# Block copies moved between probing passes, threshold formulas written with roots, and one read-out moved inside the last selection, in a top-p graph-mixing kernel

## The chip, the cores and the metric

The kernel runs on one core of a Trainium2 chip. The core has five engines that run their own instruction streams and meet at semaphores: TensorE (PE, with its weight loads as PEld), VectorE (DVE), ScalarE (ACT), GpSimd (POOL) and SyncE (SP), which only issues DMAs here. The metric is the device time of one execution in microseconds (us), as the median of the runs.

## The reference, cut to what matters

The input is 4096 nodes with 128 features and a dense 4096 x 4096 weight matrix `adj`. Two steps are done. In each, a 4096 x 4096 softmax is cut to the largest entries of each row whose sum reaches 0.9 (top-p), and both the cut softmax and the row-normalised `adj` mix the node features.

```
for n in range(STEPS):                      # STEPS = 2
    A = _top_p_attention(Xa, W1, W2, W3)    # probs * mask, rows normalised
    Xf = R @ Xf                             # R = (adj + I) / row sum
    Xa = A @ Xa
    Z = Z + Xf @ U1[n].T + Xa @ U2[n].T
...
q = X @ W1.T @ W2.T ; k = X @ W3.T
probs = softmax(q @ k.T)
keep_sorted = cumsum(sorted) - sorted < TOP_P     # TOP_P = 0.9
```

A layer norm stands ahead of the two steps and another behind them, and the input is added at the end. No full sort is done by the kernel: for each row it looks for the threshold below which 0.1 of the row's mass lies.

## The kernel before, in words

The 4096 rows are 32 tiles of 128 rows, and the kernel works on pairs of tiles: 16 pairs in each of the 2 steps. A row of logits (4096 wide) lies in one of six buffers `e`.

For one pair of tiles the work runs as follows.

- PE makes the logits in eight chunks of 1024 columns (`logits`, L934 and L935), and DVE moves each from PSUM to `e` (`evacuate`, L573) and keeps the lowest value.
- ACT takes the exponential in place (`exp`, L411), one pass of 4096 columns for each tile.
- POOL computes a first guess t0 of the threshold (`first_threshold`, L245 to L251, seven small instructions in a row for each tile). The last of them releases ACT.
- ACT probes each tile with t0: one pass that counts (`below`, L420) and one that sums the shortfall (`shortfall`, L428). From these POOL computes t1 (`second_threshold`, L269 to L280), ACT probes each tile once more with t1 (L420), and POOL computes from all of it an upper end `hi` for a window (`after_second`, L289 to L305, and `window_top`, L312 to L329).
- DVE keeps only the values below `hi` (`window`, L594, two halves of 2048 columns for each tile, each followed by eight MAX8 at L597), searches the largest of these for the exact threshold (`window_search`, L609 to L633), and sets the entries below it to zero (`masked_tile`, L766, 4096 columns). Where the window missed the threshold in one of the 128 rows, a loop (`retry`, L686 to L717) takes a new window and searches again for the whole tile.
- PE transposes the masked tile in blocks of four 128 x 128 squares (L975), sixteen blocks for a pair, through the two PSUM buffers `aux`. ACT copies each block to one of six buffers `pt` (L446, the "block copies"), and PE multiplies it with the features (`attend`, L989, into `pv`). PE also multiplies `adj` with the features (`propagate`, L953 and L960, into `sacc`) between these.
- DVE reads the row sums of `pv` (`attended`, L729 in step 0, L731 and L738 in step 1) and of `sacc` (`scaled`, L749). In step 0 ACT then scales the rows of `pv` (L490), which frees `pv` for the next pair.

The stages of neighbouring pairs overlap: in slot p, ACT and POOL probe pair p+1, DVE takes the window of pair p, ACT and PE copy and multiply pair p-1. The order on every engine is written out by hand: `slot` in the ACT part says how many block copies stand between which passes (`transposed(n)`), `slot` in the DVE part says where the window, the search and the read-outs stand, and POOL does pair after pair, one instruction at a time with a drain behind each (`op`). An engine never overtakes in its own list. In the last pair of a step DVE finishes tile 0 wholly (window, search, mask) before it starts tile 1, and reads pair 14's product (`attended`) after both.

Between the two steps PE, ACT and DVE project the new features anew (setup), and at the end ACT and DVE normalise (`final_normal`, L506, and `normed`). In the last slot of step 1 ACT's copies stand in twos, each two but the first followed by a `final_normal`.

## Time and profile before

| | before |
|---|---|
| median of 3 runs | 1903.39 us (1903.31 to 1904.09) |
| the profiled execution | 1903.88 us, span 1902.1 us |
| DVE | 1606.9 us busy (84%), 3665 instructions |
| PE | 1559.0 us busy (82%), 11874 matmuls |
| ACT | 1326.8 us busy (70%), 1288 instructions |
| POOL | 1229.8 us busy (65%), 2194 instructions |
| DMA | 144.02 MB, 76 GB/s over the span |
| chain that ended last | POOLq 34%, issue 26%, DVE 21%, PE 8% |
| ACT block copies, L446 | 512 of 595 ns |
| DVE mask, L766 | 65 of 4486 ns (64 tiles and one retry) |
| mean granted TensorE clock | 0.934 of full speed |

No engine is busy throughout. DVE is the busiest and the chain of waits runs for a third of the time through POOL's queue, whose instructions are tiny. A mean over the kernel says little; the work repeats with a period of some 52 us per pair, and one period of each step has to be read in order of time. "Idle before" in square brackets is the time in which the engine stood still ahead of that row, with what released it.

### The profile page before, as it was taken

To read this page: it belongs to the slowest core of one execution; us is meant where nothing else is said; L and a number is where in the kernel's file an instruction comes from. 1 tells how busy PE (TensorE), PEld (TensorE's weight loads), DVE (VectorE), ACT (ScalarE), POOL (GpSimd) and SP (SyncE) were. 2 spreads that over 40 slices of the span, in tenths; PEclk is the share of its full clock that TensorE was granted. 3 is DMA by queue.
4 is the path that set the end of the run, shared out by engine and by line. 5 is a ranking of instruction groups with operands and counts; after the bars stand their busy time and mean duration, and the time that the engine had idled before them with its cause. 6 is when DMAs were issued, how large, how long until landed. Compare 5 with 4: busy or idle time off the path is not lost.

```text
span 1902.1 us, 36660 instructions
## 1 busy us (share of the span) xinstructions
PE 1559.0 (82%) x11874; PEld 1378.6 (72%) x11874; DVE 1606.9 (84%) x3665; ACT 1326.8 (70%) x1288; POOL 1229.8 (65%) x2194
## 2 busy tenths in 40 slices
PE   5749888888588888898599888898888888889864
PEld 2448877877477787788568777787777777778764
DVE  6489888888889888886747998999999999899977
ACT  5858778777487777777257777777777777678823
POOL 2477776677457677666006777777777777777753
PEclk8879999999799999998799999999999999999987
DMA  2322222222122222222001422322222222222221
GB/s 63 89 72 88 84 76 77 81 82 84 56 71 77 81 80 84 87 88 67 21 1 35 148 83 75 90 82 72 81 83 84 84 84 82 70 90 85 80 68 45
DMA packets 158447, 144.02 MB, mean 76 GB/s; under 512 B 16752, under 2 KB 157168, under 8 KB 158192
## 3 DMA queue, kind: packets, MB, share of 16 engines
q1 hardware_dynamic: 158192, 141.17, 25.1%
q8 instruction: 93, 1.52, 0.3%
q14 instruction: 162, 1.33, 0.2%
HBM read 139.00 MB, written 2.10 MB: 74 GB/s over the span
## 4 chain that ended last, share of the span: by engine, by line
POOLq 34%; issue 26%; DVE 21%; PE 8%; DVEq 8%; POOL 2%; SPq 0%; DMA 0%; ACT 0%; ACTq 0%
POOLq L206 32%; DVE cand L597 8%; DVE win L594 7%; DVEq L665 3%; PE lg L934 2%; PE sacc L953 2%; PE lg L935 2%; DVE cand L624 2%; DVEq L642 2%; DVE top L613 1%; DVEq L598 1%; PE aux L975 1%; DVEq L614 1%; DVE e L766 1%; POOLq L252 1%
## 5 line engine op out<-in xcount | busy, mean ns | idle before, releaser
L420 ACT ACTIVATE junk<-e,stats 128x4096 uint8<-128x4096 f32 x128 | 474.9, 3710 | 120.6 <-POOL stats L251 72.0
L446 ACT ACTIVATE pt<-aux 128x512 f32<-128x512 f32 x512 | 283.7, 595 | 293.8 <-PE aux L975 269.5
L975 PE MATMUL aux<-ident,e 128*128 128x128 f32 x2048 | 326.3, 288 | 173.2 <-ACT pt L446 137.3
L975 PEld LDWEIGHTS aux<-ident,e 128*128 128x128 f32 x2048 | 251.3, 148 | 206.0 <-issue 97.1
L573 DVE TENSOR_SCALAR_CACHE_REDUCE e<-lg 128x1024 f32<-128x1024 f32 x256 | 309.0, 1224 | 67.4 <-PE lg L935 60.4
L597 DVE MAX8 cand<-win 128x8 f32<-128x256 f32 x1040 | 352.7, 411 | 10.0 <-issue 0.4
L594 DVE SCALAR_TENSOR_TENSOR win<-e,stats 128x2048 f32<-128x2048 f32 x128 | 301.5, 2355 | 64.7 <-POOL stats L329 56.3
L953 PE MATMUL sacc<-hE,s_ring 128*128 128x129 f32 x2048 | 295.1, 284 | 37.0 <-DVE xf L756 32.5
L953 PEld LDWEIGHTS sacc<-hE,s_ring 128*128 128x128 f32 x2048 | 271.4, 199 | 49.3 <-DVE xf L756 32.7
L989 PE MATMUL pv<-hE,pt 128*128 128x129 f32 x2048 | 283.7, 284 | 20.0 <-ACT xaE L490 20.0
L766 DVE SCALAR_TENSOR_TENSOR e<-e,sm 128x4096 f32<-128x4096 f32 x65 | 291.6, 4486 | 3.4 <-issue 0.8
L953 PE MATMUL sacc<-xf,s_ring 128*128 128x128 f32 x2048 | 284.2, 277 | 7.5 <-DMA s_ring<-in_adj_t 4.1
L989 PE MATMUL pv<-xaE,pt 128*128 128x129 f32 x2048 | 273.0, 276 | 18.6 <-DVE hE L738 18.4
L989 PEld LDWEIGHTS pv<-hE,pt 128*128 128x128 f32 x2048 | 262.9, 200 | 24.7 <-ACT xaE L490 22.7
L953 PEld LDWEIGHTS sacc<-xf,s_ring 128*128 128x128 f32 x2048 | 259.8, 192 | 19.6 <-DMA s_ring<-in_adj_t 7.7
L989 PEld LDWEIGHTS pv<-xaE,pt 128*128 128x128 f32 x2048 | 251.5, 193 | 23.3 <-DVE hE L738 21.4
L934 PE MATMUL lg<-k_hi,q 128*128 128x512 f16 x512 | 205.6, 402 | 51.2 <-DVE e L573 50.7
L428 ACT ACTIVATE junk<-e,stats 128x4096 uint8<-128x4096 f32 x64 | 237.4, 3710 | 0.7
L411 ACT ACTIVATE e<-e,stats 128x4096 f32<-128x4096 f32 x64 | 236.6, 3698 | 0.0
L935 PE MATMUL lg<-k_lo,q 128*128 128x512 f16 x512 | 204.0, 398 | 0.0
L245 POOL TENSOR_SCALAR stats<-stats 128x1 f32<-128x1 f32 x64 | 47.8, 747 | 196.6 <-ACT e L411 188.6
L934 PEld LDWEIGHTS lg<-k_hi,q 128*128 128x128 f16 x512 | 52.4, 102 | 99.6 <-DVE e L573 61.0
(178 smaller groups left out, 1987.1 us busy)
## 6 DMA issues: line engine op xcount, KB each, us to landing
s_ring<-in_adj_t SPq DMA_DIRECT2D x1024, 128.0 KB, 2.1
e<-in_x SPq DMA_DIRECT2D x4, 512.0 KB, 6.2
out<-e SPq DMA_DIRECT2D x8, 256.0 KB, 2.3
win<-in_u_t SPq DMA_DIRECT2D x4, 64.0 KB, 1.9
ident<-in_ident SPq DMA_DIRECT2D x1, 64.0 KB, 5.8
w<-in_w_tt SPq DMA_DIRECT2D x1, 64.0 KB, 3.7
k_hi<-in_gain SPq DMA_DIRECT2D x1, 64.0 KB, 9.2
k_hi<-in_shift SPq DMA_DIRECT2D x1, 64.0 KB, 5.3
```

Source lines behind the costliest of these rows:

```text
L206: pool.drain()
L420: a_(junk[:], ring(s, t)[:], ACT.Sign, bias=m[f"t{n}"][:, v:v + 1], scale=-1.0, accum_out=m[f"g{n}"][:, v:v + 1]).then_inc((g0_ready, g1_r ...
L446: a_(pt[idx % NPT][:], aux[i % 2][:], ACT.Copy).then_inc(tiles_copied, 1)
L573: v_.tensor_scalar(ring(s, 2 * pr + v)[:, CH * c:CH * (c + 1)], lg[n % 2][:], -LS, None, ALU.mult, ALU.min, accum_out=mx[:, i:i + 1]).then ...
L594: op(v_.scalar_tensor_tensor(win[:], buf[:, cols], hi[:, v:v + 1], buf[:, cols], ALU.is_lt, ALU.mult, accum_out=lh[:, NWC * v + c:NWC * v ...
L597: v_.max(c3[:, v, WC // SEG * c + sg, :], win[:, SEG * sg:SEG * (sg + 1)])
L766: return v_.scalar_tensor_tensor(buf[:], buf[:], TS[:, v:v + 1], buf[:], ALU.is_ge, ALU.mult)
L934: mm(o, q, k_hi[:, cols], start=True, stop=False)
L935: last = mm(o, q, k_lo[:, cols], start=False, stop=True)
L953: last = mm(sacc[:, DE * m:DE * m + w], s_ring[n % AB][:, 256 * j + P * m:256 * j + P * (m + 1)], src_f[s][:, t * fw[s]:t * fw[s] + w], st ...
L975: last = tr(aux[q % 2][:, P * m:P * (m + 1)], buf[:, P * t:P * (t + 1)], ident[:])
L989: last = mm(pv[:, DE * v:DE * v + D + 1], buf[:, P * j:P * (j + 1)], row_tile(srcE[s], t, D + 1), start=t == 0, stop=t == T - 1)
```

## The change

It has three parts, all of them in the instructions' order and in POOL's arithmetic.

1. ACT: in each slot four block copies (before: two) stand between the second exponential and the first probing pass, and none (before: two) between the last two probing passes. The sixteen copies stay sixteen.
2. POOL: the threshold formulas work with the root of t1/t0. `second_threshold` raises to half the exponent, clips the root and multiplies it in twice; `after_first` computes 2/t0 and, in step 0, the product of slope and t0; `after_second` and `window_top` use the root and its inverse. In exact arithmetic the results are the same.
3. DVE: in the last pair of each step `attended` of pair 14 stands between the two halves of tile 1's window, and no longer after tile 1's mask.

```
                     exp(s, p + 1, 1)
-                    transposed(2)
+                    transposed(4)
                     below(s, p + 1, 0, 0)
...
                 op(ts(m["d"], m["z"], TAIL, None, ALU.mult))
-                op(ts(m["slope"], m["sig"], -SLOPE[s][0] * ZROOT, None, ALU.mult))
+                op(ts(m["slope"], m["sig"], -0.5 * SLOPE[s][0] * ZROOT, None, ALU.mult))
                 if SLOPE[s][1]:
-                    op(ts(m["bend"], m["sig"], -2.0 * SLOPE[s][1] * ZROOT, None, ALU.mult))
+                    op(ts(m["bend"], m["sig"], -SLOPE[s][1] * ZROOT, None, ALU.mult))
+                else:
+                    op(tt(m["rise"], m["slope"], m["t0"], ALU.mult))
                 op(tt(m["rd"], m["d"], NEG1.broadcast_to([P, 2]), ALU.pow))
+                op(ts(m["it0"], m["t0"], 0.5, None, ALU.mult))
+                op(tt(m["it0"], m["it0"], NEG1.broadcast_to([P, 2]), ALU.pow))
...
-                op(ts(a, a, 0.25, 4.0, ALU.max, ALU.min))
-                ts(t1, a, t0, None, ALU.mult).then_inc(t1_ready, 1)
+                op(ts(root, a, 0.5, 2.0, ALU.max, ALU.min))
+                ts(t1, root, t0, root, ALU.mult, ALU.mult).then_inc(t1_ready, 1)
...
+                if SLOPE[s][1]:
+                    op(tt(rise, m["slope"], m["t0"], ALU.mult))
                 op(ts(a, l0, 1e-9, None, ALU.max))
                 op(tt(a, a, neg1, ALU.pow))
-                op(tt(a, a, t0, ALU.mult))
-                op(tt(a, a, m["slope"], ALU.mult))
-                op(ts(a, a, -2.0 * WEIGHT, 4.0 * WEIGHT, ALU.mult, ALU.min))
+                op(tt(a, a, rise, ALU.mult))
+                op(ts(a, a, -2.0 * WEIGHT, 2.0 * WEIGHT, ALU.mult, ALU.min))
                 op(ts(rise, a, 2.0 * WEIGHT, None, ALU.mult))
                 op(tt(a, a, a, ALU.mult))
-                op(tt(b, t0, t1, ALU.mult))
-                op(tt(b, b, half, ALU.pow))
-                op(ts(mid, b, 0.5, None, ALU.mult))
-                op(tt(b, mid, neg1, ALU.pow))
-                op(tt(gap, t1, t0, ALU.subtract))
-                op(tt(gap, gap, b, ALU.mult))
+                op(tt(iroot, root, neg1, ALU.pow))
+                op(tt(gap, root, iroot, ALU.subtract))
                 op(tt(b, gap, gap, ALU.mult))
                 op(tt(sq, a, b, ALU.add))
-                op(tt(m["rt"], t1, neg1, ALU.pow))
-                op(tt(m["rest"], m["d"], l0, ALU.subtract))
+                op(tt(rest, m["d"], l0, ALU.subtract))
+                op(tt(rest, rest, m["it0"], ALU.mult))
+                op(tt(rest, rest, iroot, ALU.mult))
...
-                op(tt(a, a, m["mid"], ALU.mult))
                 op(tt(a, m["rest"], a, ALU.subtract))
-                op(tt(a, a, m["rt"], ALU.mult))
+                op(tt(a, a, m["iroot"], ALU.mult))
...
-                if p >= 2:
+                if 2 <= p < PAIRS:
                     attended(s, p - 2)
...
-                        for v in range(2):
-                            window(s, p, v, stat[p % 3]["hi"])
-                            settled(s, p, (v,))
+                        window(s, p, 0, stat[p % 3]["hi"])
+                        settled(s, p, (0,))
+                        window(s, p, 1, stat[p % 3]["hi"], (0,))
+                        attended(s, p - 1)
+                        window(s, p, 1, stat[p % 3]["hi"], (1,))
+                        settled(s, p, (1,))
```

On ACT, a slot of step 0 from the second exponential to the last probing pass, before: `e<-e` is the exponential, `junk<-e` a probing pass, `pt<-aux` block copies.

```order
L411 ACTIVATE e,stats<-e,stats 128x4096
L446 ACTIVATE pt<-aux 128x512 x2
L420 ACTIVATE junk,stats<-e,stats 128x4096
L446 ACTIVATE pt<-aux 128x512 x2
...
L428 ACTIVATE junk,stats<-e,stats 128x4096
L446 ACTIVATE pt<-aux 128x512 x2
L420 ACTIVATE junk,stats<-e,stats 128x4096
L446 ACTIVATE pt<-aux 128x512 x2
L420 ACTIVATE junk,stats<-e,stats 128x4096
```

The same stretch with the change, where all lines stand one lower:

```order
L412 ACTIVATE e,stats<-e,stats 128x4096
L447 ACTIVATE pt<-aux 128x512 x4
L421 ACTIVATE junk,stats<-e,stats 128x4096
L447 ACTIVATE pt<-aux 128x512 x2
...
L429 ACTIVATE junk,stats<-e,stats 128x4096
L447 ACTIVATE pt<-aux 128x512 x2
L421 ACTIVATE junk,stats<-e,stats 128x4096 x2
```

Two copies went from between the last two passes to ahead of the first one.

On POOL, step 0, `after_second` before (`cst` in a row marks a power, whose exponent is a constant):

```order
L289 TENSOR_SCALAR stats<-stats 128x2
L290 TENSOR_TENSOR stats<-stats,cst 128x2
L291 TENSOR_TENSOR stats<-stats 128x2
L292 TENSOR_TENSOR stats<-stats 128x2
...
L297 TENSOR_TENSOR stats<-stats,cst 128x2
L298 TENSOR_SCALAR stats<-stats 128x2
L299 TENSOR_TENSOR stats<-stats,cst 128x2
...
L304 TENSOR_TENSOR stats<-stats,cst 128x2
L305 TENSOR_TENSOR stats<-stats 128x2
```

and with the change:

```order
L295 TENSOR_SCALAR stats<-stats 128x2
L296 TENSOR_TENSOR stats<-stats,cst 128x2
L297 TENSOR_TENSOR stats<-stats 128x2
L298 TENSOR_SCALAR stats<-stats 128x2
...
L301 TENSOR_TENSOR stats<-stats,cst 128x2
L302 TENSOR_TENSOR stats<-stats 128x2
...
L307 TENSOR_TENSOR stats<-stats 128x2
```

Four powers became two and seventeen rows thirteen; `window_top` behind it has one product less, and `after_first` ahead of it three rows more in step 0 and two more in step 1.

On DVE, the last pair of step 1 from tile 1's window on, with the change:

```order
L595 SCALAR_TENSOR_TENSOR win,lh<-e,stats 128x2048
L598 MAX cand<-win 128x8 x8
L732 RECIPROCAL sm<-pv 128x2
L739 SCALAR_TENSOR_TENSOR hE<-pv,sm,hE 128x128 x2
L595 SCALAR_TENSOR_TENSOR win,lh<-e,stats 128x2048
L598 MAX cand<-win 128x8 x8
```

The reciprocal and the two products of pair 14 stood behind tile 1's mask before; the rest of the order is unchanged, and PE's and SP's lists are the same.

## Rows read from the trace of the kernel before

**Rows 1.** Waits of the whole run: engine, line, released by: us, times, longest.
```profile
DVE win L594 <- POOL stats L329: 56.3, 16, 27.6
```
**Rows 2.** DVE in time, one pair of step 0: start, us, engine, line, operation, [idle before].
```profile
743.36 2.35 DVE L594 SCALAR_TENSOR_TENSOR win<-e,stats 128x2048 f32<-128x2048 f32 x1 [1.43 <-POOL stats L329]
...
770.69 4.48 DVE L766 SCALAR_TENSOR_TENSOR e<-e,sm 128x4096 f32<-128x4096 f32 x1
...
785.30 1.22 DVE L573 TENSOR_SCALAR_CACHE_REDUCE e<-lg 128x1024 f32<-128x1024 f32 x1 [2.96 <-PE lg L935]
...
795.79 2.35 DVE L594 SCALAR_TENSOR_TENSOR win<-e,stats 128x2048 f32<-128x2048 f32 x1 [1.43 <-POOL stats L329]
```
**Rows 3.** POOL in time, the same pair.
```profile
770.60 0.29 POOL L277 TENSOR_SCALAR stats<-stats 128x1 f32<-128x1 f32 x1 [0.17 <-issue]
771.03 4.57 POOL L278 TENSOR_TENSOR stats<-stats 128x1 f32<-128x1 f32 x1
775.77 4.08 POOL L279 TENSOR_SCALAR stats<-stats 128x1 f32<-128x1 f32 x1 [0.16 <-issue]
780.03 0.30 POOL L280 TENSOR_SCALAR stats<-stats 128x1 f32<-128x1 f32 x1 [0.18 <-issue]
...
784.10 0.71 POOL L297 TENSOR_TENSOR stats<-stats,cst 128x2 f32<-128x2 f32 x1
...
788.39 0.20 POOL L305 TENSOR_TENSOR stats<-stats 128x2 f32<-128x2 f32 x1
788.73 0.20 POOL L312 TENSOR_TENSOR stats<-stats 128x2 f32<-128x2 f32 x1
...
795.01 0.75 POOL L329 TENSOR_SCALAR stats<-stats 128x1 f32<-128x1 f32 x2 [0.18 <-issue]
```
**Rows 4.** ACT in time, the same pair: first and last probing pass.
```profile
751.49 3.71 ACT L420 ACTIVATE junk<-e,stats 128x4096 uint8<-128x4096 f32 x1 [3.81 <-POOL stats L251]
...
780.36 3.71 ACT L420 ACTIVATE junk<-e,stats 128x4096 uint8<-128x4096 f32 x1 [4.21 <-POOL stats L280]
```
**Rows 5.** PE in time, the same pair: its longest stall.
```profile
756.17 1.08 PE L975 MATMUL aux<-ident,e 128*128 128x128 f32 x4 [5.15 <-ACT pt L446]
```
**Rows 6.** The tenth pair of step 0: ACT's first pass, DVE's first mask.
```profile
541.95 3.71 ACT L420 ACTIVATE junk<-e,stats 128x4096 uint8<-128x4096 f32 x1
...
563.55 4.49 DVE L766 SCALAR_TENSOR_TENSOR e<-e,sm 128x4096 f32<-128x4096 f32 x1
```
**Rows 7.** A pair of step 1: ACT's first pass, PE's eighth block, PE's stall.
```profile
1460.49 3.71 ACT L420 ACTIVATE junk<-e,stats 128x4096 uint8<-128x4096 f32 x1 [0.40 <-POOL stats L251]
...
1461.66 0.60 PE L975 MATMUL aux<-ident,e 128*128 128x128 f32 x4
...
1496.92 0.39 PE L934 MATMUL lg<-k_hi,q 128*128 128x512 f16 x1 [3.60 <-DVE e L573]
```
**Rows 8.** End of step 0: DVE's read-out of pair 14, PE behind it.
```profile
940.35 0.17 DVE L729 RECIPROCAL ainv<-pv 128x2 f32<-128x2 f32 x1
...
941.24 2.09 PE L989 MATMUL pv<-hE,pt 128*128 128x129 f32 x8 [17.08 <-ACT xaE L490]
...
953.92 1.06 PE L989 MATMUL pv<-hE,pt 128*128 128x129 f32 x8
...
955.25 1.06 PE L989 MATMUL pv<-hE,pt 128*128 128x129 f32 x8
```
**Rows 9.** DVE: the first window of step 1 and of its last pair.
```profile
1038.64 2.35 DVE L594 SCALAR_TENSOR_TENSOR win<-e,stats 128x2048 f32<-128x2048 f32 x1 [1.68 <-POOL stats L329]
...
1823.36 2.35 DVE L594 SCALAR_TENSOR_TENSOR win<-e,stats 128x2048 f32<-128x2048 f32 x1 [6.80 <-POOL stats L329]
```
**Rows 10.** The end of step 1: ACT's fifth and sixth copy, PE's seventh block.
```profile
1873.97 1.06 ACT L446 ACTIVATE pt<-aux 128x512 f32<-128x512 f32 x2
...
1874.65 0.61 PE L975 MATMUL aux<-ident,e 128*128 128x128 f32 x4
```
**Rows 11.** PE behind the pair with the retry (the ninth of step 0).
```profile
518.02 1.97 PE L975 MATMUL aux<-ident,e 128*128 128x128 f32 x8 [20.44 <-DVE sm L666]
```

20 lines of the change are left out of this document (10 added, 10 removed).

## The prediction

> **What bounds the kernel now.** I read the page's table of busy times first, and no engine there is full. So I went to the waits of the whole run: DVE's window waits for POOL's last instruction of `window_top` in 16 of the 32 pairs [rows 1]. Then I laid the four engines' rows of one pair of step 0 side by side in order of time, and the same for step 1.
>
> In step 0 the reader is to see a loop over DVE and POOL. A window starts at 743.36, the next at 795.79, a period of 52.43 us, and both starts follow an idle time of 1.43 us that POOL ends [rows 2]. From the window's start to the first mask DVE takes 27.33 us (743.36 to 770.69), and two masks of 4.5 us follow, until about 779.9: 36.5 us of DVE alone. Meanwhile POOL needs four more instructions for t1 of the second tile. L277 starts at 770.60, just ahead of the mask. L278 and L279 then take 4.57 and 4.08 us for work of a fraction of that, and each ends with a mask. L280 is left for 780.03 [rows 3]. Only then can `after_second` and `window_top` run, 34 small instructions until 795.76. The loop is 36.5 us of DVE and 15.9 us of POOL, in turn.
>
> In step 1 the search is two rounds longer, the masks come later, and POOL has t1 before them. There the loop is DVE's own, with PE's stalls around the logits in it: PE stands 3.60 us until DVE has emptied a logits buffer [rows 7]. In the middle of step 1 POOL is never waited for: of the sixteen waits, two are in step 1, at its first and its last window [rows 9].
>
> **POOL's formulas.** From L280 to the end of L329, the change takes out two powers, one product with a constant, and two products of tensors (one in `after_second`, one in `window_top`). A power takes 0.71 us and 0.16 until the next, 0.87 (784.10) [rows 3]. A product of tensors goes from 788.39 to 788.73, 0.34 [rows 3]. One with a constant is 0.2 and a gap of 0.16, 0.36. The sum is 2 x 0.87 + 0.36 + 2 x 0.34 = 2.78 us a pair of step 0. It lies on the loop wherever DVE waits for L329.
>
> Added are three instructions in `after_first` of step 0: 0.34 + 0.36 + 0.87 = 1.6 us. They push t1 of the first tile back, for which ACT comes only after four passes. t1 of the second tile waits for ACT's shortfall pass in any case, so they cost nothing. Step 1 saves 2.4 us, but L312 follows there after both masks, ahead of DVE's need: nothing, save where POOL is waited for. That is the first window of step 1, where DVE waits 1.68 us [rows 9]: -1.7. In the last pair of step 1 DVE waits 6.80 [rows 9], but there ACT's later passes (next part) eat the gain, because more of `after_second` falls behind the masks: I count -0.1, with bounds of -2.4 and +0.5.
>
> What is late next in step 0? The gain of 2.78 is more than DVE's wait of 1.43, so it all counts only if DVE itself gets faster between its masks and its next window. Between them it waits 2.96 us for PE's logits [rows 2], because PE is behind.
>
> **ACT's copies.** PE is behind since it stood still for 5.15 us, for a copy that waited behind ACT's first pass; at 756.17 its four squares take 1.08 us against the 0.60 of a row at full clock, so the granted clock fell to 1.2 GHz as well [rows 5, 7]. In that same time ACT stood for 3.81 us ahead of that pass, waiting for POOL's t0 [rows 4]. Two copies take 1.1 us and fit into it. PE then goes on by two blocks, catches up 3.6 us or more, and the 2.96 us go. I expect DVE ready 11.5 us after its masks and `hi` 13.1 us after them, so that DVE still waits some 1.7 us for POOL and the whole 2.78 counts. The two copies that are gone between the last passes give nothing there: that pass waits 4.21 us for t1 [rows 4].
>
> The copies cost something where ACT doesn't wait. In the second and the tenth pair of step 0 DVE is the later one, POOL starts ahead of the window, and ACT's first pass follows its copies with no idle time (541.95), with the mask 21.6 us behind [rows 6]. The seventh and eighth block come off PE only then, so the first pass starts some 2.8 us later, t1 of the second tile runs into both masks as it does in the other pairs, and these two periods grow by about 0.6 each. The ninth pair, with the retry, gains nothing.
>
> In step 1 ACT waits for t0 only 0.40 us (1460.49), while PE starts the eighth block at 1461.66 [rows 7]. All passes come 2.4 us later there. t1 is still ready before the mask, and POOL before the window. PE's stall moves from the copies to the logits: 3.60 becomes some 4.6 us. The clock already falls behind such stalls in most pairs, and part of a longer stall is at the low level for nothing. I take zero. The bounds come from two rows: at the low level one block's products take 2.09 us against 1.06 [rows 8], so two more such blocks a pair, 2 us x 14 = +28, and no fall of the clock any more, about as much the other way.
>
> **The last pair.** In step 0 DVE reads pair 14 only at 940.35, behind both masks. PE has waited 17.08 us by then and does all 16 products and 12 transposes of pair 15 afterwards, one of each in 1.33 us (953.92 to 955.25) [rows 8]. With the read-out in the middle of the window, five products and four transposes are done during the search, 4 x 1.33 + 0.9 = 6.2 us, and PE starts 0.4 us sooner: -6.6. All of it is on the path, since the next step's setup starts from that product. In step 1 ACT's fifth copy stands behind the first `final_normal`, which waits for the moments that DVE takes after the last mask. It ends at 1874.6 and PE's seventh block follows at 1874.65 [rows 10]. That doesn't move, so no gain; and PE now comes to it after an idle time instead of in full swing. At the low level it loses about as much as in the two first blocks at 941.24, 2 x 1.03: +2.1, bounds 0 and +2.6.
>
> **The sum.** Step 0: the first pair, six periods to the ninth pair and five from the eleventh window on are 12 x 2.78 = -33.4; the two others +1.2. End of step 0 -6.6, first window of step 1 -1.7, last window -0.1, end +2.1. Together -38.5. The profiled execution took 1903.88 us (1902.1 of span and 1.8 around it), 0.5 above the median: 1903.9 - 38.5 - 0.5 = 1865.
>
> **The rivals.**
> - DVE takes POOL's place (PE stays late): only the 1.43 us of waiting go, 12 x 1.43 = 17, 16 less than above: 1881. For it speaks the 2.96 us wait for PE, against it that its cause is removed.
> - The margin at the mask is lost: L277 starts 0.09 us ahead of the mask. One jitter back and it hangs in the first mask, L278 in the second, and t1 is 0.7 us later in eleven pairs: 1873. Against it: both ends of the margin hang on the same start.
> - t1 of the second tile escapes the masks, as it does in the tenth pair before, and stays out: the period becomes DVE's own, 48 us, 1.7 less in eleven pairs: 1846. Against it: ACT's later first pass.
> - Step 1 loses to the clock: 14 pairs by 1 us, 1879.
> - Slower than before: the retry. The formulas are equal only in exact arithmetic. Rounding may put `hi` of one of 8192 rows on the wrong side; then DVE repeats window and search for a whole tile. PE's wait behind the one retry is 20.44 us [rows 11]. At that price, one more gives 1885, and from two more on the kernel is slower (1906; three 1926).
> - A new power of `after_first` is in flight when the fourth window half starts, 0.45 us before its end. In the trace L277 runs 0.20 us into the mask, which takes its usual 4.48 us [rows 2, 3], so I count nothing. If the one that is first did hold up the other, DVE would lose 0.45 us in 14 pairs, 6 us: 1871. The Trainium skill states this rule in "SBUF — State Buffer", section "Who interferes with whom": the one that issues first, GpSimd or a DVE instruction with two SBUF inputs, holds the shared pair for its whole duration. By that rule the sum would be 1871; for POOL behind a mask the trace agrees with it (4.57 us), for a mask behind POOL it doesn't.
>
> **How the numbers follow.** The forecast (1860 to 1870) gets 0.56, DVE in POOL's place 0.12, the lost margin 0.10, the escape 0.07, the clock in step 1 0.08, the power in flight 0.03, the retry 0.04. A range of 1856 to 1881 leaves out the escape, the retry and part of two others, some 0.18. A measurement of this kernel can tell 0.2% (3.8 us) from no change. Faster by more than that is every case but the retry: 0.95; within it 0.02; slower 0.03.
>
> **What would show it.** In the changed profile: L280's successor still at the end of the second mask in step 0 and 12.6 us from there to `hi`; step 0's period 49.65 us; DVE's wait for `hi` about 1.7 us and no wait for logits near 3 us; ACT's wait for t0 about 2.7 us; PE's 5.15 us stall cut to 1.5. At the end of step 0 a product row before the last mask. In step 1 ACT's first pass with no wait for POOL, and the period within 1 us of before. It would be wrong if the period in step 0 were bound by PE's logits, if the masks' count were not 65, or if step 1 grew.

## The result, and the profile after

The changed kernel takes 1925.98 us (median of 4 runs, 1925.54 to 1927.01) where the kernel before took 1903.72 (1903.31 to 1904.09) on the same chip: a ratio of 1.0118, 95% interval 1.01 to 1.0135. It is 22 us slower. The forecast was 1865 us, faster, with a range up to 1881: wrong by 61 us and on the wrong side.

The waits of the whole run, in the changed kernel (engine, line <- whom it waited for: us in total, times, longest). Lines have shifted by up to six: L595 is the window, L574 DVE's read of the logits, L421 ACT's probing pass, L251, L284 and L330 the ends of `first_threshold`, `second_threshold` and `window_top`.

```profile
DVE e L574 <- PE lg L939: 113.4, 69, 5.4
ACT junk L421 <- POOL stats L284: 82.7, 16, 6.1
DVE win L595 <- POOL stats L330: 30.1, 2, 24.8
ACT junk L421 <- POOL stats L251: 13.1, 3, 6.9
```

The same waits in the kernel before:

```profile
DVE e L573 <- PE lg L935: 60.4, 45, 3.3
ACT junk L420 <- POOL stats L280: 47.4, 12, 4.5
ACT junk L420 <- POOL stats L251: 72.0, 28, 10.7
```

DVE's wait for POOL ahead of its windows was the loop that the prediction built on (56.3 us in 16 places [rows 1]). It is gone but for two places, as meant. What stands in its place is DVE's wait for PE's logits, 113.4 us instead of 60.4, which the change was to take away; and ACT's last probing pass waits longer for t1, 82.7 us instead of 47.4.

Where the time went is read from the starts of DVE's windows. The table gives the time from the first to the last window of step 0, from there to the first window of step 1, and from that to the window of step 1's last pair, for the kernels of this study but the one with the slip. These columns are read from one execution of each, the profiled one; the last column has the median of the timed runs. The two can differ: the profiled execution of "logits ahead of the third block" took 1889.6 us, the quickest of ten.

The experiments ran on other chips than the two kernels compared here, and the kernel before ran at 1897 to 1901 us there. The changed kernel itself was not run on them. So a difference between its 1926.0 and the time of an experiment may be off by some 3 to 6 us. The step columns hold better: the kernel with the stall filled in step 1 has the changed kernel's instructions in step 0, ran on one of those chips, and has 826.9 there against 827.1.

| kernel | step 0 | between | step 1 | time |
|---|---|---|---|---|
| before | 804.9 | 137.9 | 784.7 | 1903.7 |
| changed | 827.1 | 130.2 | 795.3 | 1926.0 |
| copies alone | 826.4 | 138.6 | 799.3 | 1939.1 |
| formulas alone | 755.9 | 136.2 | 777.4 | 1841.5 |
| last pair alone | 804.1 | 131.8 | 781.4 | 1892.2 |
| changed, copies back | 756.3 | 127.9 | 781.6 | 1840.2 |
| changed, logits ahead of the third block | 793.4 | 127.6 | 795.8 | 1896.1 |
| changed, two copies ahead of ACT's last pass | 777.0 | 129.6 | 798.6 | 1876.3 |
| changed, copies moved in step 1 only | 756.1 | 128.2 | 796.3 | 1854.8 |
| changed, three copies instead of four | 776.4 | 128.1 | 794.5 | 1872.6 |
| changed, the two copies behind the first pass | 827.1 | 130.5 | 795.9 | 1928.9 |
| copies back, six units behind the logits | 773.4 | 129.9 | 780.7 | 1856.8 |
| copies back, last pair in step 0 only | 756.7 | 129.5 | 773.8 | 1833.7 |
| changed, DVE's mask waits for t1 | 801.6 | 130.1 | 795.4 | 1900.6 |
| changed, PE's stall filled in step 1 | 826.9 | 130.5 | 769.7 | 1902.6 |
| the third last, and PE's stall filled | 756.0 | 128.0 | 767.5 | 1824.5 |

Of the changed kernel against before: step 0 is 22.2 us longer, the passage between the steps 7.7 shorter, step 1 10.6 longer, the first window starts 4.6 earlier and from the last pair's window to the end it is 1.7 longer.

One pair of step 0 of the changed kernel, all engines in order of time (start us, length us, engine, line; the bracket is the idle time before and who ended it). It answers to [rows 2 to 5].

```profile
706.74 2.33 DVE L595 SCALAR_TENSOR_TENSOR win<-e,stats 128x2048 f32<-128x2048 f32 x1
712.15 0.66 PE L979 MATMUL aux<-ident,e 128*128 128x128 f32 x4 [0.84 <-ACT pt L447]
714.62 0.60 ACT L447 ACTIVATE pt<-aux 128x512 f32<-128x512 f32 x1 [1.18 <-PE aux L979]
733.73 0.32 POOL L278 TENSOR_SCALAR stats<-stats 128x1 f32<-128x1 f32 x1 [4.64 <-ACT junk L429]
734.08 4.49 DVE L767 SCALAR_TENSOR_TENSOR e<-e,sm 128x4096 f32<-128x4096 f32 x1
734.23 4.50 POOL L281 TENSOR_SCALAR stats<-stats 128x1 f32<-128x1 f32 x1 [0.17 <-issue]
738.67 4.49 DVE L767 SCALAR_TENSOR_TENSOR e<-e,sm 128x4096 f32<-128x4096 f32 x1
738.87 4.71 POOL L282 TENSOR_TENSOR stats<-stats 128x1 f32<-128x1 f32 x1
744.53 3.71 ACT L421 ACTIVATE junk<-e,stats 128x4096 uint8<-128x4096 f32 x1 [5.99 <-POOL stats L284]
744.64 0.39 PE L938 MATMUL lg<-k_hi,q 128*128 128x512 f16 x1 [1.63 <-DVE e L574]
748.47 1.09 ACT L447 ACTIVATE pt<-aux 128x512 f32<-128x512 f32 x2
749.12 1.11 PE L979 MATMUL aux<-ident,e 128*128 128x128 f32 x4 [3.44 <-ACT pt L447]
752.07 1.23 DVE L574 TENSOR_SCALAR_CACHE_REDUCE e<-lg 128x1024 f32<-128x1024 f32 x1 [5.03 <-PE lg L939]
756.49 0.75 POOL L330 TENSOR_SCALAR stats<-stats 128x1 f32<-128x1 f32 x2 [0.17 <-issue]
761.19 2.33 DVE L595 SCALAR_TENSOR_TENSOR win<-e,stats 128x2048 f32<-128x2048 f32 x1
```

Read it from the copies on. Where before PE stood 5.15 us for a copy [rows 5], it now stands 0.84; 1.5 was forecast. But ACT's first pass now stands behind the eighth block, for which ACT waits 1.18 us. So `second_threshold` of the second tile starts at 733.73, 0.35 us ahead of the first mask, and two of its five instructions last as long as the two masks (4.50 and 4.71 us). t1 is ready at 744.5, behind both, and ACT's last pass runs from 744.53. The copies of the next pair's first two blocks stand behind that pass, until 748.47. PE's third block waits for the first of them, 3.44 us, and in PE's list it stands ahead of the logits of chunk 3. DVE waits 5.03 us for these. POOL has hi at 757.24, 3.9 us ahead of the window. The period is 761.19 - 706.74 = 54.45 us, bound by DVE, POOL, ACT and PE in turn: the masks hold up t1, t1 the last pass, the pass the copies, the copies PE's third block, and that block DVE's logits. Only POOL's last part, from t1 to hi, is out of it.

That t1 comes behind both masks is not new: before it was ready 0.6 us behind them (780.33 [rows 3] against the end of this second mask, 779.77), now 1.3 us. New is that PE stands and waits for the copies behind the pass. The second mask before:

```profile
775.28 4.49 DVE L766 SCALAR_TENSOR_TENSOR e<-e,sm 128x4096 f32<-128x4096 f32 x1
```

The Trainium skill, "SBUF — State Buffer", section "Who interferes with whom", calls the port pair that DVE and GpSimd share an exclusive lock, has a DVE instruction with two SBUF inputs contend with a GpSimd instruction that reads SBUF, and says that issue order decides who blocks. For POOL behind DVE's masks the two rows of 4.50 and 4.71 us agree. The other direction is taken up in the last section.

TensorE's granted clock around this place in the changed kernel (us from the start, length, PE busy us, PEclk, DMA share, GB/s):

```profile
704.00:748.00 44.00, 37.87 (x318) 1.00 0.31 91
748.00:755.00 7.00, 5.88 (x20) 0.53 0.00 1
```

Behind the two idle times of 1.63 and 3.44 us PE is granted 0.53 on average, that is 1.2 GHz from the end of the second one to about 755, just where DVE waits for its logits.

### The profile page after: what moved, and what is told of

Read it like the earlier page. It is cut to its first block, busy times and chain, and to the rows that moved or that the text cites. A ratio compares the mean times of both kernels' runs of the same rounds, so it can differ in the third digit from the quotient of the medians.

```text
span 1924.1 us, 36532 instructions
## 1 busy us (share of the span) xinstructions
PE 1581.7 (82%) x11874; PEld 1377.0 (72%) x11874; DVE 1605.9 (83%) x3665; ACT 1328.7 (69%) x1288; POOL 1203.3 (63%) x2130
## 4 chain that ended last, share of the span: by engine, by line
POOLq 31%; DVE 22%; issue 22%; PE 13%; DVEq 8%; POOL 1%; DMA 1%; ACT 0%; SPq 0%; ACTq 0%
POOLq L206 29%; DVE cand L598 7%; DVE win L595 7%; DVEq L666 3%; PE sacc L957 3%; PE lg L938 3%; PE lg L939 2%; DVE cand L625 2%; DVEq L643 2%; PE aux L979 2%; DVE top L614 1%; DVEq L599 1%; DVEq L615 1%; DVE e L574 1%; DVE e L767 1%
## 5 line engine op out<-in xcount | busy, mean ns | idle before, releaser
L421 ACT ACTIVATE junk<-e,stats 128x4096 uint8<-128x4096 f32 x128 | 474.6, 3708 | 97.9 <-POOL stats L284 82.7
L979 PE MATMUL aux<-ident,e 128*128 128x128 f32 x2048 | 335.5, 293 | 175.9 <-ACT pt L447 113.7
L979 PEld LDWEIGHTS aux<-ident,e 128*128 128x128 f32 x2048 | 257.6, 151 | 218.5 <-ACT pt L447 134.4
L574 DVE TENSOR_SCALAR_CACHE_REDUCE e<-lg 128x1024 f32<-128x1024 f32 x256 | 309.2, 1224 | 119.1 <-PE lg L939 113.4
L595 DVE SCALAR_TENSOR_TENSOR win<-e,stats 128x2048 f32<-128x2048 f32 x128 | 301.4, 2355 | 38.6 <-POOL stats L330 30.1
L957 PE MATMUL sacc<-hE,s_ring 128*128 128x129 f32 x2048 | 289.1, 280 | 34.2 <-DVE xf L757 28.4
L957 PEld LDWEIGHTS sacc<-hE,s_ring 128*128 128x128 f32 x2048 | 265.8, 196 | 48.4 <-DVE xf L757 28.6
L938 PE MATMUL lg<-k_hi,q 128*128 128x512 f16 x512 | 220.3, 430 | 82.7 <-DVE e L574 82.1
L993 PE MATMUL pv<-hE,pt 128*128 128x129 f32 x2048 | 274.6, 277 | 5.5 <-ACT xaE L491 5.5
L993 PEld LDWEIGHTS pv<-hE,pt 128*128 128x128 f32 x2048 | 253.3, 194 | 9.8 <-ACT xaE L491 7.6
L939 PE MATMUL lg<-k_lo,q 128*128 128x512 f16 x512 | 218.4, 426 | 0.0
L245 POOL TENSOR_SCALAR stats<-stats 128x1 f32<-128x1 f32 x64 | 20.9, 326 | 237.0 <-ACT e L412 231.3
## 6 DMA issues: line engine op xcount, KB each, us to landing
s_ring<-in_adj_t SPq DMA_DIRECT2D x1024, 128.0 KB, 2.1
```

What stands on the lines that cost most here:

```text
L421: a_(junk[:], ring(s, t)[:], ACT.Sign, bias=m[f"t{n}"][:, v:v + 1], scale=-1.0, accum_out=m[f"g{n}"][:, v:v + 1]).then_inc((g0_ready, g1_r ...
L574: v_.tensor_scalar(ring(s, 2 * pr + v)[:, CH * c:CH * (c + 1)], lg[n % 2][:], -LS, None, ALU.mult, ALU.min, accum_out=mx[:, i:i + 1]).then ...
L595: op(v_.scalar_tensor_tensor(win[:], buf[:, cols], hi[:, v:v + 1], buf[:, cols], ALU.is_lt, ALU.mult, accum_out=lh[:, NWC * v + c:NWC * v ...
L938: mm(o, q, k_hi[:, cols], start=True, stop=False)
L939: last = mm(o, q, k_lo[:, cols], start=False, stop=True)
L957: last = mm(sacc[:, DE * m:DE * m + w], s_ring[n % AB][:, 256 * j + P * m:256 * j + P * (m + 1)], src_f[s][:, t * fw[s]:t * fw[s] + w], st ...
```

## The experiments

The theory at their start (theory 1): the moved copies are the cause, by the chain above; the formulas by themselves are good. Rival theory 2: the quicker formulas let POOL start ahead of the window, and that turned the order of the pair. Rival theory 3: only TensorE's clock is to blame.

### The three parts of the change, each by itself

Copies alone, on the kernel before:

```diff
                     exp(s, p + 1, 1)
-                    transposed(2)
+                    transposed(4)
                     below(s, p + 1, 0, 0)
```

> The kernel before with one edit alone: four copies of blocks instead of two ahead of ACT's first probing pass. Theory 1 (the copies are the cause: PE comes early, then stands behind ACT's last pass, since its third block stands ahead of the logits of chunk 3 in its list): step 0 gets the period of the changed kernel, 54.4 us, since POOL's hi, some 16.7 us after the masks, is ready before DVE, 18.0 us after them. Step 0 grows by 22 us, step 1 by 10.6 as in the changed kernel, no gain elsewhere: 1936 us. Theory 2 (the faster formulas let POOL start ahead of the window and that turns the order of the pair): the copies alone do little, 1900 to 1907. Theory 3 (only TensorE's clock): half of the 37 us of additional low stretches, 1922.

Measured: 1939.13 us against 1898.77, ratio 1.0216 (1.0195 to 1.0236). All ratios of this part are against the kernel before on the same chip. Here too DVE waits 5.0 us in most pairs of step 0, 107.0 us in the whole run, for PE's logits: the chain is there in full without the new formulas.

Formulas alone (the edits in `after_first`, `second_threshold`, `after_second`, `window_top`, and a factor 2 in the retry loop's `retry_open` that belongs to them):

> The kernel before with POOL's formulas by roots alone. Theory 1: with DVE no longer waiting for POOL, exp and t0 come early against the window, ACT's first pass starts some 3 us earlier against it (no copy holds it), t1 of the second tile is done ahead of the masks as in the tenth pair before, and the period of step 0 goes to that pair's 49.7 or less: 13 x 2.7 = 35 us, and 4.6 at the first window and 1.7 at the first window of step 1: 1862 us. If DVE only takes POOL's place: 1.43 us a pair, 1880. Theory 2: slower than before, as the changed kernel, 1920 or more.

Measured: 1841.45 us, ratio 0.9703 (0.9682 to 0.9724). That is 21 us quicker than theory 1 had it: a pair of step 0 takes 48.3 us, not 49.7.

The last pair alone (`window` with its `parts`, and the two places of `attended`):

> The kernel before with the read-out of the last pair but one inside the last selection alone. All theories: 7.8 us less from the last window of step 0 to the first of step 1, 1.6 more at the tail: 1897.5 us. If the change there is bound up with the copies, nothing: 1904.

Measured: 1892.21 us, ratio 0.9965 (0.9946 to 0.9983): 6.6 us less (3 to 10 by the interval), where 6.2 were expected.

The changed kernel with the copies back in their old places:

```diff
                     exp(s, p + 1, 1)
-                    transposed(4)
+                    transposed(2)
                     below(s, p + 1, 0, 0)
```

> The changed kernel with the copies back in their old places (formulas and last pair stay). Theory 1: the sum of the two above, step 0 at 49.7 us a pair or less: 1862 - 6.2 = 1856 us. Theory 2: the loss stays, 1915 or more. Theory 3 (clock only): the loss of the clock goes and the gain forecast stays, 1865 to 1880.

Measured: 1840.16 us, ratio 0.9689 (0.9664 to 0.9714), 16 us under theory 1's 1856.

Theories 2 and 3 fall: the formulas alone are the quickest part, 57 us, and the copies alone cost 40. The parts don't add up. Alone they come to +40.4 - 57.3 - 6.6 = -23.5 us, together they give +22: in a kernel that has the formulas, the copies cost some 81 to 86 us (+22 against -58.6, each on its own chip, or 1926 against 1840).

The same pair of the changed kernel with the copies back, with the first pass and the instructions to t1:

```profile
655.60 2.33 DVE L595 SCALAR_TENSOR_TENSOR win<-e,stats 128x2048 f32<-128x2048 f32 x1
661.32 3.71 ACT L421 ACTIVATE junk<-e,stats 128x4096 uint8<-128x4096 f32 x1
679.94 0.31 POOL L278 TENSOR_SCALAR stats<-stats 128x1 f32<-128x1 f32 x1 [3.15 <-ACT junk L429]
681.99 0.34 POOL L284 TENSOR_SCALAR stats<-stats 128x1 f32<-128x1 f32 x1 [0.18 <-issue]
682.92 4.48 DVE L767 SCALAR_TENSOR_TENSOR e<-e,sm 128x4096 f32<-128x4096 f32 x1
685.86 3.71 ACT L421 ACTIVATE junk<-e,stats 128x4096 uint8<-128x4096 f32 x1
695.13 1.23 DVE L574 TENSOR_SCALAR_CACHE_REDUCE e<-lg 128x1024 f32<-128x1024 f32 x1 [0.55 <-PE lg L939]
702.04 0.75 POOL L330 TENSOR_SCALAR stats<-stats 128x1 f32<-128x1 f32 x2 [0.17 <-issue]
703.88 2.33 DVE L595 SCALAR_TENSOR_TENSOR win<-e,stats 128x2048 f32<-128x2048 f32 x1
```

ACT's first pass starts 5.72 us after the window; before it was 8.13 (751.49 - 743.36 [rows 2, 4]), and in the changed kernel it is 8.37 (715.11 - 706.74). L284 ends at 682.33, 0.6 us ahead of the mask. The two masks still catch one POOL instruction each (L297 takes 3.72 us, L298 4.48), but these stand behind t1, in `after_second`, and hi is ready 1.1 us ahead of the window all the same. The last pass runs beside the masks, the copies behind it wait for PE and not PE for them, and DVE waits 0.55 us for logits instead of 5.03. The period is 48.3 us, the "escape" of the prediction's rivals.

### Inside step 0: which link of the chain

PE's third block behind the logits of chunk 3, in the changed kernel:

```diff
                     logits(s, p + 1, 2)
-                    transposed(2)
                     logits(s, p + 1, 3)
+                    transposed(2)
                     transposed(3)
```

> The changed kernel with PE's third block moved behind the logits of chunk 3 in PE's list (one line swapped). Theory 1 says the block's wait for a copy behind ACT's last pass (3.44 us) starves DVE (5.03, 1.33 and 0.24 us). Chunk 3 is then read right behind chunk 2, but chunk 4 waits for the two blocks: they start at the same time, two blocks of 1.1 us at the low clock and the logits of 1.7 behind them, so chunk 4 comes some 1.6 us earlier than now. Period 54.4 - 1.6 = 52.8, fourteen pairs, 22 us less: 1904 us. Rival 1 (t1 behind both masks is the whole cause, PE's order is nothing): 1926. Rival 2 (the wait was DVE's only loss, all 6.6 us of it go until POOL binds, hi being ready 3.9 us ahead of the window): 1871.

Measured: 1896.10 us, ratio 0.9981 (0.9961 to 1.0001), some 27 to 30 us less than the changed kernel where 22 were expected. In the profiled execution step 0 is 33.7 us shorter, its pairs 50.6 to 52.1 us; step 1 doesn't change. The link is real and somewhat stronger than thought.

ACT's copies of the next pair's first two blocks ahead of its last pass, in step 0 (`copy_block` does what the loop in `transposed` did, and the next slot starts with these two counted as done):

```diff
...
-                    transposed(2)
+                    transposed(16 - done)
+                    if s == 0 and p >= 0:
+                        copy_block(s, p, 0)
+                        copy_block(s, p, 1)
                     below(s, p + 1, 1, 1)
```

> The changed kernel with ACT's copies of the next pair's first two blocks ahead of its last probing pass, in step 0. ACT stands idle there for 5.99 us, and the two blocks are off PE 1.9 us before the pass starts. Theory 1: PE's third block needn't wait behind the pass, DVE gets its logits in time and is ready ahead of POOL; POOL's hi comes 13.9 us after the masks, 3.9 us ahead of the window now. Period 50.5 us, fourteen pairs: 1871 us. It doesn't get down to the 48.3 of the kernels without the moved copies, since t1 is still behind both masks. Rival 1 (first pass and t1 alone): 1926. Rival 2 (with DVE early, the pair falls back into the quick order as well): 1845.

Measured: 1876.26 us, ratio 0.9866 (0.9845 to 0.9887); 1871 was expected. The lines of one of its pairs (L439 is the copy here, L602 the window, L945 the logits):

```profile
653.30 4.54 POOL L284 TENSOR_SCALAR stats<-stats 128x1 f32<-128x1 f32 x1 [0.18 <-issue]
656.03 1.08 ACT L439 ACTIVATE pt<-aux 128x512 f32<-128x512 f32 x2 [3.63 <-PE aux L986]
657.88 3.71 ACT L421 ACTIVATE junk<-e,stats 128x4096 uint8<-128x4096 f32 x1 [0.77 <-POOL stats L284]
670.56 2.35 DVE L602 SCALAR_TENSOR_TENSOR win<-e,stats 128x2048 f32<-128x2048 f32 x1 [1.43 <-POOL stats L330]
```

The two copies are done before the pass, in time in which ACT had stood idle. t1 is still late (L284 lasts as long as the second mask), and DVE waits for POOL again, 1.43 us here and 0.9 to 2.5 in most pairs. The periods are 49.1 to 50.4 us. That is the state which the prediction had forecast for the change, at its 49.65: what the forecast lacked in step 0 is the wait for the copies behind the pass.

Three copies instead of four ahead of the first pass:

```diff
                     exp(s, p + 1, 1)
-                    transposed(4)
+                    transposed(3)
                     below(s, p + 1, 0, 0)
```

> The changed kernel with three copies instead of four ahead of ACT's first pass. The seventh block's copy ends at 713.4 in the pair that starts at 706.74, so the first pass starts 1.7 us earlier, and POOL's five instructions to t1 of the second tile begin 2.1 us ahead of the mask instead of 0.35. Theory 1 (a cliff: what counts is whether these run into the masks): four of the five escape, the last hangs in the first mask at most, the last pass and the copies behind it start 4.5 us earlier, and step 0 comes to 48.3 to 50.5 us a pair: 1850 us, up to 1875. Rival (each copy ahead of the pass costs its share): half of the loss, 1883.

Measured: 1872.62 us, ratio 0.9845 (0.9818 to 0.9872), inside the theory's span, but at its upper end and 22 us above the value named. Most of its pairs alternate, 48.6 to 48.9 and 50.4 to 52.1 us. POOL's rows in two pairs in a row, whose first masks start at 646.56 and 695.38:

```profile
646.56 4.62 POOL L284 TENSOR_SCALAR stats<-stats 128x1 f32<-128x1 f32 x1 [0.17 <-issue]
696.07 3.88 POOL L283 TENSOR_SCALAR stats<-stats 128x1 f32<-128x1 f32 x1 [0.16 <-issue]
700.13 4.55 POOL L284 TENSOR_SCALAR stats<-stats 128x1 f32<-128x1 f32 x1 [0.18 <-issue]
```

In one pair only the last instruction on the way to t1 meets a mask, in the next two do. The first kind are the pairs of 48.6 to 48.9 us, the second those of 50.4 to 52.1. So the loss is no cliff between three and four copies but goes in steps, by how many masks t1 is held up, and the kernel goes to and fro over them.

The two copies right behind the first pass:

```diff
                     exp(s, p + 1, 1)
-                    transposed(4)
-                    below(s, p + 1, 0, 0)
                     transposed(2)
+                    below(s, p + 1, 0, 0)
+                    transposed(4)
                     shortfall(s, p + 1, 0)
```

> The changed kernel with the two moved copies right behind ACT's first pass instead of ahead of it: as many copies are done before the shortfall pass, but the first pass isn't held by the eighth block. Theory 1 (what costs is that the pass waits for PE's seventh and eighth block): the pass starts 5.7 us after the window as without the change, t1 of the second tile comes 1.0 us later than there (683.3 against a mask at 682.9, so its last instruction runs into the first mask at most), and hi some 1.6 us later, which just about meets the window. Step 0 at 48.3 to 49.2 us a pair, step 1 as in the kernel without the moved copies or up to 14 us more: 1850 us, 1840 to 1865. Rival (the count of copies ahead of t1 costs, wherever they stand): 1900 or more.

Measured: 1928.87 us, the loss in full. A miss, and the rival's side. The window of this pair starts at 709.08, the first mask at 736.39:

```profile
714.80 3.71 ACT L421 ACTIVATE junk<-e,stats 128x4096 uint8<-128x4096 f32 x1
721.92 0.60 ACT L447 ACTIVATE pt<-aux 128x512 f32<-128x512 f32 x1 [1.18 <-PE aux L979]
736.12 0.31 POOL L278 TENSOR_SCALAR stats<-stats 128x1 f32<-128x1 f32 x1 [4.64 <-ACT junk L429]
736.60 4.44 POOL L281 TENSOR_SCALAR stats<-stats 128x1 f32<-128x1 f32 x1 [0.17 <-issue]
```

The first pass is free, 5.72 us after the window, but then ACT waits the same 1.18 us for the eighth block ahead of the shortfall pass, and L278 starts 27.04 us after the window: 26.99 in the changed kernel, 24.34 with the copies back. My expectation took the eighth block to be off PE by then. So it isn't the first pass that matters. With eight copies ahead of either pass, the chain to t1 is 2.7 us longer (two copies and ACT's waits for PE), where the margin at the mask is 0.6.

That left two readings: the masks, or the lateness of ACT's chain as such. To part them, DVE's first mask was made to wait for t1:

```diff
                 dve.drain()
+                if s == 0 and pr + 1 < PAIRS:
+                    dve.wait_ge(t1_ready, s * T + 2 * pr + 4)
                 for v in tiles:
                     masked_tile(s, pr, v)
```

> The changed kernel with one more wait on DVE in step 0: the first mask of a pair waits until POOL has t1 of the next pair's second tile. Theory 1 (t1's five instructions on POOL must not fall behind the masks): POOL needs 2.6 us for them from 733.73 in the pair that starts at 706.74, so the mask starts at about 736.4 instead of 734.1, 2.3 us later, and ACT's last pass runs beside the masks instead of behind them. The pair then takes the 48.3 us of the kernel without the moved copies plus these 2.3, 50.6, up to 51.5 where POOL's hi comes late: fourteen pairs by 3.5 us, 1877 us, although a wait was added. Rival (ACT's chain being late is what costs, and DVE is on the path): 2.3 us more a pair, 1958.

Measured: 1900.61 us, 25 us less than the changed kernel. One of its pairs (L769 is the mask here):

```profile
715.37 0.34 POOL L284 TENSOR_SCALAR stats<-stats 128x1 f32<-128x1 f32 x1 [0.18 <-issue]
715.75 4.49 DVE L769 SCALAR_TENSOR_TENSOR e<-e,sm 128x4096 f32<-128x4096 f32 x1 [2.18 <-POOL stats L284]
```

A wait of 2.18 us was added on the busiest engine, and a pair takes 51.2 to 51.9 us (one 52.8) instead of 52.8 to 54.5. The rival would have made it 56.6. That the masks on DVE hold up POOL's instructions is thereby shown as one cause; PE's wait behind ACT's last pass, which the two reorderings above took away, is the other link of the same chain. The size was off: I had multiplied a full 3.5 us by fourteen pairs, while the pairs of the changed kernel are 54.5 us at most and 52.8 to 53.7 in several, and the new period is at the upper end of the 50.6 to 51.5 that were expected.

### Step 1 and the clock

> The changed kernel with the moved copies in step 1 only; step 0 has them in their old places. Theory 1: step 0 as without the copies (48.3 us a pair), and step 1 keeps its own loss, 795.3 us from first to last window against 781.6: 1840 + 13.7 = 1854 us. Rival (step 1's loss is carried over from the state step 0 ends in, the copies cost nothing there): 1840.

Edit: `transposed(2 if s == 0 else 4)` ahead of the first pass. Measured: 1854.80 us, step 1 at 796.3, step 0 at 756.1. The copies cost step 1 about 15 us by themselves (796.3 against 781.6); nothing is carried over from step 0.

To see whether that is the clock, PE's stall was filled in step 1 of the changed kernel with products whose results nobody reads:

```diff
                     propagated(1)
+                    if s == 1:
+                        for _ in range(30):
+                            mm(pv[:, 264:512], q16[:, 0:P], k_hi[:, 0:248], start=True, stop=True)
                     logits(s, p + 1, 2)
```

> The changed kernel with 30 products of 248 columns that nobody reads ahead of the logits of chunk 2 on PE, in step 1, where PE stands 4.3 us. At full clock they take some 3.1 us and fit. Theory (the loss in step 1 is the clock that falls behind the stall): the falls go in most pairs, and step 1 comes from 795.3 us to the 773.8 of the quickest kernel or a little less: 1904 us. Rival (the stall itself, not the clock): 1926, or more where the products run at the low level.

Measured: 1902.59 us; step 1 takes 769.7 us instead of 795.3, and each of its pairs 51.1 to 51.5 us, but for the first (53.7) and the one ahead of the last window (49.5). First the changed kernel, then the filled one, at the same place of a pair:

```profile
1514.08 0.61 PE L938 MATMUL lg<-k_hi,q 128*128 128x512 f16 x1 [4.32 <-DVE e L574]
1516.09 1.23 DVE L574 TENSOR_SCALAR_CACHE_REDUCE e<-lg 128x1024 f32<-128x1024 f32 x1 [0.93 <-PE lg L939]
1514.00:1520.00 6.00, 5.92 (x19) 0.52 0.00 0
```

```profile
1502.83 0.39 PE L938 MATMUL lg<-k_hi,q 128*128 128x512 f16 x1 [1.15 <-DVE e L574]
1503.05 0.38 PE L939 MATMUL lg<-k_lo,q 128*128 128x512 f16 x1
1503.00:1509.00 6.00, 6.00 (x37) 1.00 0.09 25
```

Behind a stall of 4.32 us each product of the logits takes 0.61 to 0.63 us at a granted clock of 0.52; behind one of 1.15 us it takes 0.38 at 1.00, and DVE doesn't wait. The granted clock over a whole step of the filled kernel, first step 0 (not filled), then step 1 (filled), from first to last window (length, PE, PEld, DVE, ACT and POOL busy, PEclk, DMA share, GB/s):

```profile
92.60:919.50 826.90, 675.18 (x5135) 595.80 (x5136) 690.34 (x1497) 589.49 (x550) 538.47 (x915) 0.91 0.26 77
1050.00:1819.70 769.70, 706.20 (x5743) 638.04 (x5744) 716.42 (x1647) 575.12 (x496) 581.43 (x1018) 1.00 0.31 91
```

### Going for a quicker kernel

Without the moved copies, the early read-out of the last pair but one in step 0 only (`if 2 <= p < PAIRS + s` and `if s == 0` ahead of the new `attended`):

> The kernel without the moved copies, with the early read-out of the last pair but one in step 0 only. It gives back the 1.6 us of the tail: 1838.5 us. Rival: the tail was noise, 1840.

Measured: 1833.70 us, ratio 0.966 (0.9643 to 0.9677). From the last pair's window to the end it takes 78.6 us (1831.5 - 1752.9) instead of 81.1 (1838.2 - 1757.1), a little more than expected. More than that, 7.8 us, comes from the middle of step 1, where the two kernels have the same instructions, and some 3 us are lost again ahead of the first window and between the steps. The pairs of step 1 take 51.1 us where the clock holds and up to 54.4 where it falls, and how many fall isn't the same from kernel to kernel. So of these 6.5 us only the tail's 2.5 can be put down to the edit.

On top of it, PE's stall in step 1 filled with 26 products as above:

> The quickest kernel so far (formulas, last pair in step 0 only; 1833.7 us) with 26 such products in step 1. Theory (clock): its remaining pairs of 52.6 to 54.3 us lose up to 1.5 us where a fall of the clock goes, 1828 us. Rival (these pairs are long for DVE's own search): 1834.

Measured: 1824.46 us, ratio 0.9617 (0.9595 to 0.9639), the quickest. The pairs of step 1 that took up to 54.3 us take 51.1 to 51.5, so what they took above that was the clock and not DVE's search. Step 1 is 6.3 us shorter by it (767.5 against 773.8); the rest of the 9 us lies where the kernels are the same.

Two more tries were slower. `TAIL_RX = 6` instead of 8, with the copies back:

> The changed kernel without the moved copies (1840 us), and six instead of eight units of the second product behind the logits on PE. Where TensorE's clock falls behind the stall of 3.3 to 3.6 us ahead of the logits in step 1, it has two units of 0.44 us less to do at the low level and stands 0.9 us less: 1835 us, down to 1830. Rival (DVE binds everywhere): 1840. Rival (the units now stand between the blocks that ACT's copies and so t1 wait for, and the margin of 0.6 us at the first mask of step 0 goes): 1860 or more.

Measured: 1856.79 us, the second rival. Here is ACT's last pass and the first mask of one of its pairs:

```profile
694.46 0.31 POOL L278 TENSOR_SCALAR stats<-stats 128x1 f32<-128x1 f32 x1 [4.28 <-ACT junk L429]
695.42 4.49 DVE L767 SCALAR_TENSOR_TENSOR e<-e,sm 128x4096 f32<-128x4096 f32 x1
704.75 3.71 ACT L421 ACTIVATE junk<-e,stats 128x4096 uint8<-128x4096 f32 x1 [4.26 <-POOL stats L284]
```

L278 starts 0.96 us ahead of the mask, and it takes 2.4 from there to the end of L284 (679.94 to 682.33 above): t1 is behind both masks again, and most pairs take 49.6 to 50.0 us.

`TAIL_RX = 4`:

> As the kernel with six units behind the logits, with four: twice its effect, 1830 us, or 1840 if DVE binds, or 1860 and more if the margin of t1 at the mask goes.

Measured: 2105.47 us, ratio 1.1101. That is a slip of the edit, not a finding: the call `propagated(TAIL_RX - 5)` then asks for minus one unit, which the slice of the list takes as all but the last. The rows show it, three of PE with 40, 28 and 40 products of `propagate` in a row (758.26 to 775.15) ahead of the first product with `pt`.

## Why the prediction was wrong

**The step that failed** is the one on ACT's copies: "Two copies take 1.1 us and fit into it. PE then goes on by two blocks, catches up 3.6 us or more, and the 2.96 us go. I expect DVE ready 11.5 us after its masks". Two things in it were off, and a third was left out.

- The gap was taken from the trace of before, but the other half of the change closes it. ACT's 3.81 us were a wait for t0 from a POOL that started late [rows 4]. With POOL early, t0 is ready soon after the exp: ACT waits for it in 3 places in the changed kernel instead of 28, and the moved copies lie on the way to t1. They and their waits for PE make it 2.7 us longer than in the kernel with the copies back (26.99 against 24.34 us). Against the kernel before it is hardly later (the first pass 8.37 us after the window instead of 8.13), so this is why t1 doesn't escape the masks; of the loss against the kernel before it makes at most the 0.8 us a pair by which t1 is later.
- PE did catch up, and that was worth less than nothing: this is what turned the sign. Before, PE came so late to its third block that the copy for it was done; 2.96 us of lateness covered ACT's last pass. Early, it stands 3.44 us behind that pass, and DVE waits 5.03 us instead of 2.96. With the two copies ahead of that pass instead, a pair takes 49.1 to 50.4 us, about the forecast's 49.65. I didn't read on in PE's list to what stands between the blocks and the logits. DVE is ready 17.9 us after the masks (743.3 to 761.19), not 11.5.
- PE's own idle times then brought the low clock onto the logits. No run takes that alone out of step 0. Behind the stall of 3.44 us the first four products of the logits are slow in every pair; the pairs where it ends with these four take 52.8 and 53.0 us, those with eight slow ones 54.2 to 54.5. So the longer stretch alone costs some 1.5 us a pair, an estimate; what the first four cost stays open.

**The rival called the escape** ("t1 escapes the masks and stays out", 1846 us, a chance of 0.07) was the right account of the formulas alone: they give 48.3 us a pair, as that rival had it (48), and 1841 us. The prediction put against it just what decided it, "ACT's later first pass". But I never asked what the kernel does with one part of the change only. The formulas were underpriced at 33 us (57 measured), the copies at +1 (40 alone, some 81 to 86 beside the formulas).

**Step 1** was priced at zero, with bounds of +28 and about as much the other way. It lost 10.6 us; that the stall moves to the logits was right (3.60 became 4.32), that this costs nothing was not. Of the thirteen pairs in the middle of step 1, products of the logits behind the stall take 0.63 us in nine of the kernel before and in all thirteen of the changed one. The rival "Step 1 loses to the clock" (14 us, a chance of 0.08) is what happened there, nearly at its price. The filled stall gives 25.6 us back; from that I estimate that the kernel before had about 15 us of this loss too (784.7 against 769.7).

**What held.** POOL's formulas are shorter by the sum: from the first instruction of `after_second` to hi it takes 12.6 us (744.67 to 757.24), as forecast. End of step 0 and first window of step 1 were to give 8.3 us together and gave 7.7. The last window and the tail were to cost 2.0 and cost 1.7. PE's stall of 5.15 us fell to 0.84, below the 1.5 forecast. The retry rival didn't occur: there are still 65 masks. The power in flight cost nothing: the windows of step 0 take 2.38 us at most. The lost margin at the mask happened as a part of the chain, as that rival had it: L281 starts 0.15 us behind the mask, and t1 is ready 1.3 us behind both masks instead of 0.6, where the rival had 0.7 later.

**Why the sign was so sure**: of the six rivals four were ways to gain less and one to gain more; only the retry made the kernel slower. None let the change make a wait that wasn't there, although two of its parts were each priced on the trace of a kernel without the other.

## What to carry to other kernels

Price each part of a change by itself, and then once more on the timeline that the other parts leave: an idle time read from the old trace may be the very wait which another part removes. When an engine is to come earlier, read its list on to the next instruction that needs another engine: a late engine hides such waits, and an early one stands in them, perhaps at a lower clock. Before a queue of small POOL instructions is delayed by a few tenths, look how far ahead of a long DVE instruction it ends, and which of its instructions would be caught: one that another engine waits for comes later by up to the whole of the long one, one that nobody waits for soon costs little.

## What the hardware showed

- POOL instructions of 0.2 to 0.6 us last 3.7 to 4.7 us when they start during a mask of 4.49 us on DVE, one for each mask. Which one is caught decides the price: with two caught on the way to t1 and the copies behind ACT's last pass a pair took 54.4 us, with two caught behind t1 48.3.
- It works the other way round too, with a long POOL instruction. In the last pair of step 1, where POOL adds the shift to the input, one of 1.27 us is in flight when the second half of DVE's first window starts, and that half takes 3.07 us instead of 2.35. The kernel with the copies back:

```profile
1762.01 1.27 POOL L350 TENSOR_TENSOR e<-e,k_hi 128x512 f32<-128x512 f32 x1
1762.36 3.07 DVE L595 SCALAR_TENSOR_TENSOR win<-e,stats 128x2048 f32<-128x2048 f32 x1
```

  In the kernel before it is 2.87, in the changed one 2.71. A POOL power of 0.71 us on 2 columns that starts 0.03 us ahead of a mask (682.89 against 682.92) leaves it at 4.48. So the prediction's remark that a mask behind POOL isn't held up is right for such small instructions and not in general.
- Adding a wait of 2.18 us a pair to the engine with the most work made step 0 25.5 us shorter.
- Behind idle times of 3.2 to 3.7 us in step 1 of the kernel before, TensorE's products ran at 1.2 GHz in nine of thirteen pairs, at once or some products later; behind the 4.32 us of the changed kernel in all thirteen. With these its pairs took up to 54.3 us; filled down to 1.15 us of idle time, they took 51.1 to 51.5. Products that nobody reads were worth 25.6 us of step 1 in one kernel and 6.3 in the quickest.
- What stays open: why the clock fell in four of thirteen pairs more with a stall of 4.3 us than with one of 3.2 to 3.7, beyond the length of the stall itself, and why kernels with the same instructions there differ in which pairs it hits.
